# The causal mask of the last unit of a step: zeros by POOL after the exponential instead of a product on PE

## The chip, the cores and the metric

The kernel runs on one core of a Trainium2 chip. The metric is the device time of one execution in microseconds; the median of three runs of the kernel before is 407.09 us. The core's engines work side by side and meet at semaphores: PE (matrix products; PEld is its loading of weights), DVE (vector), ACT (exponentials and other functions), POOL (a second, general engine) and SP, which here issues transfers. ACT issues a few transfers too.

## What is computed

Sixteen sequences of 128 tokens of width 128 pass through two layers. The first has an attention over a context and a mixture of eight experts, the second has a causal attention over the same context and a gated network with three-valued weights. The part that matters here is the second attention, with 16 heads of width 8:

```python
scores = jnp.einsum('bhqd,bhkd->bhqk', Q, K) / np.sqrt(D_KEY).astype(np.float32)
scores = jnp.where(mask[:, None, None, :] == 0, NEG_INF, scores)
causal = jnp.triu(jnp.ones((Nq, Nk), dtype=jnp.bool_), k=1)
scores = jnp.where(causal[None, None, :, :], NEG_INF, scores)
attn = jax.nn.softmax(scores, axis=-1)
out = jnp.einsum('bhqk,bhkd->bhqd', attn, V)
```

A query may use no later key. Whether a later key's score is lowered before the exponential or its probability is set to zero after it gives the same sum, since the maximum that is subtracted is taken over permitted keys alone.

## The kernel before

Both attentions are built by one function, `attention`, with `layer` 0 or 1. One sequence is one step b of 0 to 15. Its 16 heads are four units q = 0 to 3 of four heads, and a unit's scores are one 128x512 tile. The steps are software-pipelined: in the turn of step b, PE computes the scores of b+2, the shifted scores of b, and the products with the values of b-1.

For each step the order on PE is written by hand: the transpose of the next maxima (L1016, `turn_maxima`), scores of units 0 and 1 (L967 adds the mask, L971 the heads' products), shifted scores of units 0 and 1 (L989), scores of units 2 and 3, the transpose of an earlier output (L1040), the products with the values (L1006), the output projection (L1044), shifted scores of units 2 and 3 (L989, before the fourth unit the mask product L985), and the transpose of the sums (L1034). I call the start of L1016 the end of a step, and number steps by the b of the turn.

DVE takes the row maxima of the scores (L1104, two a step), splits them into three parts (L1112, L1115), and normalises the output (L1122, L1124). In steps 6 to 17 it also prepares the tokens of the final network in pieces: variance (L114 to L124), normalising (L393), and scales (L404 to L413). In the second attention's first steps it handles the queries of the last group of sequences (L233, L262, L264). ACT takes exponentials (L1177), copies the turned maxima (L1189), the sums (L1182) and the projected rows (L1200).

POOL's order in a step is: zeros for later keys in the probabilities of units 0 and 1 (`causal`, L1259), the fill of the value tile (L1251), the addition of the projected rows to x (L1264), in some steps a root (L386), and then `causal` for the rest of the selected units, which is unit 2. The tuple `selected = (0, 1, 2)` says which units are handled so. The fourth unit, q = 3, isn't among them: PE adds a large negative number to its later keys by L985, a product of the identity with the constant tile `lower`, ahead of its four products. PE's product with the values of a selected unit waits for `causal_done`, that of another only for the exponential. `lower` is made at the start on POOL by a memset and an affine select.

Of the kernel before, what the change touches and what calls it, by code (L numbers as in the profile page):

```python
# [7 lines left out]
ALU = mybir.AluOpType  # L8
# [3 lines left out]
BF16 = mybir.dt.bfloat16  # L12
# [3 lines left out]
P = 128  # L16
# [5 lines left out]
HQ = 4  # L22
NQ = H // HQ
# [11 lines left out]
MASKED = -1e30  # L35
# [18 lines left out]
def wait(eng, sem, value):  # L54

    if isinstance(value, int) and value <= 0:
        return
    eng.wait_ge(sem, value)
# [377 lines left out]
def main_kernel(nc, t):  # L436
    with ExitStack() as ctx:
        def sb(name, shape, dt):
            return ctx.enter_context(nc.sbuf_tensor(name, shape, dt))

        c = {

            "x": sb("x_all", [P, B, D], F32), "st": sb("st_all", [P, B, 6], F32),
            "mean": sb("mean", [P, B], F32), "vareps": sb("vareps", [P, 2 * B], F32),
            "rstd": sb("rstd", [P, 2 * B], F32), "half": sb("half", [P, 2 * B], F32),
            "ident": sb("ident", [P, P], F32), "identb": sb("identb", [P, P], BF16),
            "ones": sb("ones", [P, P], F32), "magic": sb("magic", [P, 2], F32),
            "upper": sb("upper", [P, P], BF16),
            "lower": sb("lower", [P, P], BF16),
            "attn_w": sb("attn_w", [P, 2, 4, D], F32),  # L450
            "attn_bias": sb("attn_bias", [P, 2], F32),
            "row_bias": sb("row_bias", [P, 2, D], F32),
# [111 lines left out]
def context(nc, t, c):  # L564


    x_all, ident, identb, upper = c["x"], c["ident"], c["identb"], c["upper"]
    attn_w, k_rows, q_rows, ctx_t, mean, rstd = (c["attn_w"], c["k_rows"], c["q_rows"], c["ctx_t"], c["mean"], c["rstd"])
    with ExitStack() as ph:
# [67 lines left out]
        def on_gpsimd(pool):  # L637
            pool.memset(warm[:], 0.0).then_inc(ones_ready, 1)
            pool.memset(ident[:], 0.0).then_inc(made, 1)
            pool.memset(identb[:], 0.0).then_inc(made, 1)  # L640
            pool.memset(upper[:], 0.0).then_inc(made, 1)
            pool.memset(c["lower"][:], 0.0).then_inc(made, 1)
            pool.memset(c["half"][:], -0.5).then_inc(consts, 1)
            pool.memset(c["ones"][:], 1.0).then_inc(consts, 1)
            for n, value in enumerate((MAGIC, -MAGIC)):
                pool.memset(c["magic"][:, n:n + 1], value).then_inc(consts, 1)
            pool.memset(c["zero"][:], 0.0).then_inc(consts, 1)
            pool.wait_ge(made, 4)
            for tile in (ident, identb):
                pool.affine_select(out=tile[:], in_=tile[:], compare_op=ALU.not_equal, fill=1.0, base=0,  # L650
                                   pattern=[[-1, P]], channel_multiplier=1).then_inc(consts, 1)

            pool.affine_select(out=upper[:], in_=upper[:], compare_op=ALU.is_ge, fill=MASKED, base=0,
                               pattern=[[-1, P]], channel_multiplier=1).then_inc(consts, 1)
            pool.affine_select(out=c["lower"][:], in_=c["lower"][:], compare_op=ALU.is_ge, fill=MASKED, base=0,
                               pattern=[[1, P]], channel_multiplier=-1).then_inc(consts, 1)
            pool.memset(one_rows[:], 1.0).then_inc(ones_ready, 1)
            pool.wait_ge(consts, 9)

            def root(n):  # L660

                a, b = roots[n]
                pool.wait_ge(stats_step, STAT_STEPS if n == 0 else 2 * STAT_STEPS + 1)
                pool.tensor_tensor(rstd[:, a:b], c["vareps"][:, a:b], c["half"][:, a:b], ALU.pow).then_inc(stats_step, 1)

            def third(n):

                pool.wait_ge(second_ready, split_before(n) + 1)
                pool.tensor_tensor(parts[:, n, 2], rest[:, n], parts[:, n, 1], ALU.subtract).then_inc(third_ready, 1)

            pool.memset(q_rows[:].rearrange("p s h t -> p (s h t)").bitcast(U32), 0).then_inc(rows_clear, 1)
            root(0)
            third(0)
            pool.memset(c["negs"][:], 0.0).then_inc(c["cleared"], 1)
            pool.memset(c["v_aug"][:], 0.0).then_inc(c["cleared"], 1)
            pool.wait_ge(c["cleared"], 2)
            for s in range(2):
                pool.memset(c["v_aug"][:, s, :, 0:4:3, DK:DK + 1], 1.0).then_inc(c["cleared"], 1)
            root(1)
            root(2)  # L680
            for n in range(N):
                if n not in (0, FAST):
                    third(n)
# [60 lines left out]
        def on_tensor(pe):  # L744
            def turn(g):
                pe.wait_ge(xn_ready, (g + 1) * G)

                wait(pe, xt_ready, g - 1)
                for j in range(G):
                    last = pe.transpose(ps_x[:, g % 2, j * P:(j + 1) * P], xn[:, g * G + j, :], ident[:])  # L750
                last.then_inc(t_done, 1)

            def values(g):

                wait(pe, v_ready, g - 1)
                for j in range(G):
                    last = pe.matmul(ps_v[:, g % 2, j * D:(j + 1) * D], ctx_t[:, (g * G + j) * P:(g * G + j + 1) * P],
                                     attn_w[:, 0, 2, :], start=True, stop=True)
                last.then_inc(v_done, 1)

            for n, (kind, g) in enumerate(UNITS):

                if kind == "k":
                    if g == 0:
                        pe.wait_ge(wk_in, 16)
                    pe.wait_ge(ctx_in[g], 16)
                    wait(pe, copied, n - 1)
                    wait(pe, rest_ready, n - 1)
                    pe.matmul(ps_p[:, n % 2, :], attn_w[:, 0, 1, :], ctx_t[:, g * GT:(g + 1) * GT],
                              start=True, stop=True).then_inc(p_done, 1)  # L770
                else:
                    if g == 0:
                        pe.wait_ge(consts, 9)
                    turn(g)
                    if g == 0:
                        pe.wait_ge(w_in, 32)
                    values(g)
                    pe.wait_ge(xt_ready, g + 1)
                    wait(pe, copied, n - 1)
                    wait(pe, rest_ready, n - 1)  # L780
                    pe.matmul(ps_p[:, n % 2, :], attn_w[:, 0, 0, :], xn_t[:, g, :],
                              start=True, stop=True).then_inc(p_done, 1)
# [41 lines left out]
def attention(nc, t, c, layer):  # L824
# [6 lines left out]
    with ExitStack() as ph:  # L831
# [13 lines left out]

            return b < B - 2

        selected = (0, 1, 2) if layer == 1 else ()
        negs, neg_t, probs, v_aug = c["negs"], c["neg_t"], c["probs"], c["v_aug"]
        o_t, inv, o, oo_t, y = c["o_t"], c["inv"], c["o"], c["oo_t"], c["y"]  # L850
        ps_s = [psum("ps_s0_", [P, 2, W], F32)]
# [103 lines left out]
        def on_tensor(pe, beside):  # L955
# [19 lines left out]
            def shifted_scores(b, q):  # L975
                r = b % SLOTS
                n = b * NQ + q
                if q == 0:

                    wait(pe, neg_laid[r], laid(b))  # L980

                wait(pe, exp_done, n - 1)
                masked = layer == 1 and q not in selected
                if masked:
                    pe.matmul(ps_e[:, q % 2, :], identb[:], c["lower"][:].unsqueeze(1).to_broadcast([P, HQ, P]),  # L985
                              start=True, stop=False, skip_group_check=True)
                for j in range(HQ):
                    h = head(q, j)
                    last_mm = pe.matmul(ps_e[:, q % 2, j * P:(j + 1) * P], k_rows[:, r, h, :], q_rows[:, r, h, :],  # L989
                                        start=not masked, stop=True, skip_group_check=True)  # L990
                last_mm.then_inc(shifted, 1)

            def values(b, q):
                n, s = b * NQ + q, b % 2
                if q == 0:
                    wait(pe, vaug_ready, b + 1)


                    wait(pe, ot_ready, b)
                    wait(pe, negt_ready, min(b + 3, B))  # L1000
                wait(pe, exp_done, n + 1)
                if q in selected:
                    wait(pe, causal_done, b * len(selected) + selected.index(q) + 1)
                for j in range(HQ):
                    pair = v_aug[:, s, head(q, j) // 2].rearrange("p a c -> p (a c)")
                    last_mm = pe.matmul(ps_v[VW * j:VW * (j + 1), (q // 2) * P:(q // 2 + 1) * P],  # L1006
                                        pair[:, (q % 2) * VW:(q % 2 + 1) * VW], probs[:, s, q, j * P:(j + 1) * P],
                                        start=(q % 2 == 0), stop=(q % 2 == 1))
                last_mm.then_inc(pv_done, 1)
# [1036 lines left out]
```

## Time and profile before

| | |
|---|---|
| runs | 404.39, 407.43, 407.09 us; median 407.09 |
| profiled execution | 402.55 us, its span 400.8 us |
| PE busy | 339.3 us (85%) |
| DVE busy | 265.6 us (66%) |
| ACT busy | 218.4 us (54%) |
| POOL busy | 124.4 us (31%) |
| shares of the chain that ended last | PE 58%, DVE 19%, DMA 6%, SP's queue 6%, ACT 5% |
| the 48 selects L1259 on POOL | 29.9 us together |
| the 16 mask products L985 | 379 ns for one by its row's median |

The times of rows are counted from the span's start. A row in order of time gives start, length, engine, line and operation, output and inputs, how many instructions are merged in it, and in brackets how long the engine had been idle and what ended that. The matmul rows overlap, since matmuls are pipelined; what one costs PE's queue is read from start to start. The chain follows the last instruction back, at each step to what released it.

### The profile page before, as it was taken

The page shows a single profiled execution, that of the slowest core. Times are in us where ns is not written, and L with a number is a line of the kernel's source. Part 1 is how long each engine was busy: PE and PEld are TensorE (multiplying, and loading weights), DVE is VectorE, ACT ScalarE, POOL GpSimd, SP SyncE. Part 2 cuts the span into 40 slices and gives each one's busy share as a digit, 9 for nine tenths or more (in the row PEclk, how much of TensorE's full clock was granted, in tenths as well). Part 3 has the DMA queues.
Part 4 walks back from the last instruction along what each step waited for, and adds up shares of the span by engine and source line. Part 5 has one row for each costly group of instructions (what it writes and reads, how often), then busy time and mean ns, then how long its engine had stood idle before and what let it go on. Part 6 is the DMA issues. An engine that isn't in the chain of part 4 may idle for free.

```text
span 400.8 us, 9568 instructions
## 1 busy us (share of the span) xinstructions
PE 339.3 (85%) x3349; PEld 246.2 (61%) x3354; DVE 265.6 (66%) x729; ACT 218.4 (54%) x440; POOL 124.4 (31%) x195
## 2 busy tenths in 40 slices
PE   2585779999969999999999999868999999755754
PEld 0353658887743677767677776645777777523533
DVE  6676665989736644662534535476778999379894
ACT  2234346787846655444334343324666677767784
POOL 8525051153641111011010010113665656414232
PEclk9968598999998999999999999998999999987897
DMA  6648864445172003720161100023365430000111
GB/s 186 163 130 211 207 168 137 160 140 152 30 208 83 2 0 65 153 47 2 39 197 40 26 13 0 0 44 108 90 182 138 128 125 11 4 1 0 28 34 46
DMA packets 54103, 35.05 MB, mean 87 GB/s; under 512 B 38744, under 2 KB 46256, under 8 KB 54064
## 3 DMA queue, kind: packets, MB, share of 16 engines
q1 hardware_dynamic: 44032, 31.43, 28.8%
q10 hardware_dynamic: 10032, 3.10, 3.3%
q8 instruction: 24, 0.39, 0.4%
q14 instruction: 15, 0.12, 0.1%
HBM read 24.60 MB, written 9.44 MB: 85 GB/s over the span
## 4 chain that ended last, share of the span: by engine, by line
PE 58%; DVE 19%; DMA 6%; SPq 6%; ACT 5%; issue 4%; ACTq 1%; DVEq 0%
PE ps_h L1548 14%; PE ps_ym L1558 14%; DVE negs L1104 6%; PE ps_vn L1006 5%; PE ps_e L989 4%; PE ps_s L971 4%; DMA x_all<-in_x 3%; PE ps_s L967 2%; PE ps_oy L1044 2%; DMA q_rows<-q_dram 2%; SPq L136 2%; SPq L133 2%; DVE in_xh L393 1%; PE ps_oy L1034 1%; DVE gu L1811 1%
## 5 line engine op out<-in xcount | busy, mean ns | idle before, releaser
L1104 DVE TENSOR_REDUCE negs<-ps_s 128x8 f32<-128x1024 f32 x64 | 77.9, 1219 | 14.5 <-PE ps_s L971 13.9
L1177 ACT ACTIVATE probs<-ps_e 128x512 f32<-128x512 f32 x128 | 69.6, 595 | 19.5 <-PE ps_e L989 18.4
L1461 DVE SCALAR_TENSOR_TENSOR x_all<-ps_ym,c_g,x_all 128x128 f32 (+1 forms) x128 | 36.0, 344 | 63.2 <-PE ps_ym L1558 63.0
L1558 PEld LDWEIGHTS ps_ym<-w,hid 128*128 128x128 f32 x512 | 60.8, 192 | 9.2 <-issue 6.7
L1674 ACT ACTIVATE hid<-ps_h,b 128x512 f32<-128x512 f32 x64 | 43.2, 684 | 35.7 <-PE ps_h L1548 34.3
L1548 PE MATMUL ps_h<-tok_t,w 128*128 (+1 forms) x128 | 62.1, 608 | 0.3 <-ACT tok_t L1659 0.3
L1558 PE MATMUL ps_ym<-w,hid 128*128 128x128 f32 x512 | 62.2, 276 | 0.0
L971 PE MATMUL ps_s<-k_rows,q_rows 96*128 96x128 bf16 x512 | 47.5, 229 | 3.8 <-DVE rest L716 1.9
L989 PE MATMUL ps_e<-q_rows,k_rows 128*128 128x128 bf16 x512 | 44.5, 226 | 2.9 <-DMA q_rows<-neg_t 2.7
L971 PEld LDWEIGHTS ps_s<-k_rows,q_rows 96*128 96x128 bf16 x512 | 37.7, 103 | 13.4 <-issue 4.4
L989 PEld LDWEIGHTS ps_e<-q_rows,k_rows 128*128 128x128 bf16 x512 | 35.8, 102 | 7.7 <-DMA q_rows<-neg_t 3.0
L1259 POOL TENSOR_SCALAR_AFFINE_SELECT probs<-probs 128x512 f32<-128x512 f32 x48 | 29.9, 639 | 26.3 <-ACT probs L1177 25.2
L1006 PE MATMUL ps_vn<-probs,v_aug 128*32 128x128 f32 x1024 | 36.0, 282 | 0.5 <-issue 0.3
L1548 PEld LDWEIGHTS ps_h<-tok_t,w 128*128 128x128 f32 x128 | 22.6, 195 | 20.5 <-issue 14.9
L1006 PEld LDWEIGHTS ps_vn<-probs,v_aug 128*32 128x32 f32 x1024 | 26.9, 112 | 5.0 <-issue 1.3
L1251 POOL TENSOR_TENSOR v_aug<-v_all,zero 128x128 f32<-128x128 f32 x32 | 14.6, 457 | 47.7 <-PE ps_vn L1006 47.6
L967 PE MATMUL ps_s<-upper,identb 128*128 128x512 bf16 x64 | 24.8, 388 | 2.5 <-DVE x_all L1461 1.9
L1182 ACT ACTIVATE o_t<-ps_vn 128x256 f32<-128x256 f32 x32 | 12.3, 383 | 18.5 <-PE ps_vn L1006 18.5
L1122 DVE RECIPROCAL inv<-ps_oy 128x16 f32<-128x16 f32 x32 | 8.1, 254 | 20.4 <-PE ps_oy L1034 20.4
L228 POOL TENSOR_TENSOR q_rstd<-q_vareps,half 128x4 f32<-128x4 f32 x4 | 4.0, 1009 | 56.3 <-DVE q_vareps L124 56.3
L1189 ACT ACTIVATE neg_t<-ps_vn 48x128 bf16<-48x128 bf16 x32 | 8.5, 264 | 21.1 <-PE ps_vn L1016 18.9
L1949 PE MATMUL ps_tf<-ident,gr 128*128 128x128 f32 x64 | 11.7, 311 | 9.6 <-ACT gr L1889 9.6
(215 smaller groups left out, 545.0 us busy)
## 6 DMA issues: line engine op xcount, KB each, us to landing
k_rows<-k_dram SPq DMA_DIRECT2D x32, 144.0 KB
q_rows<-q_dram SPq DMA_DIRECT2D x32, 144.0 KB
k_rows<-k_dram SPq DMA_DIRECT2D x16, 288.0 KB
q_rows<-q_dram SPq DMA_DIRECT2D x16, 288.0 KB
k_dram<-parts SPq DMA_DIRECT2D x35, 128.0 KB, 2.7
w<-in_w SPq DMA_DIRECT2D x16, 128.0 KB, 2.7
q_dram<-parts SPq DMA_DIRECT2D x15, 128.0 KB, 2.2
q_dram<-parts ACTq DMA_DIRECT2D x9, 128.0 KB, 2.5
```

Source lines behind the costliest of these rows:

```text
L967: pe.matmul(ps_s[q // 2][:, q % 2, :], identb[:], c["upper"][:].unsqueeze(1).to_broadcast([P, HQ, P]), start=True, stop=False, skip_group_ ...
L971: last_mm = pe.matmul(ps_s[q // 2][:, q % 2, j * P:(j + 1) * P], q_rows[0:ROW_MAX, r, h, :], k_rows[0:ROW_MAX, r, h, :], start=(layer == 0 ...
L989: last_mm = pe.matmul(ps_e[:, q % 2, j * P:(j + 1) * P], k_rows[:, r, h, :], q_rows[:, r, h, :], start=not masked, stop=True, skip_group_c ...
L1006: last_mm = pe.matmul(ps_v[VW * j:VW * (j + 1), (q // 2) * P:(q // 2 + 1) * P], pair[:, (q % 2) * VW:(q % 2 + 1) * VW], probs[:, s, q, j * ...
L1104: dve.tensor_reduce(negs[:, b % 2, pair * PAIR:(pair + 1) * PAIR], ps_s[pair][:].rearrange("p n (h k) -> p (n h) k", h=HQ), AX_X, ALU.max, ...
L1177: act.activation(probs[:, s, q, :], ps_e[:, q % 2, :], ACT.Exp, scale=SCALE).then_inc(exp_done, 1)
L1251: pool.tensor_tensor(v_aug[:, b % 2, :, 0:4:3, 0:DK], c["v"][:, layer, b, :].rearrange("p (g n d) -> p g n d", n=2, d=DK), c["zero"][:].re ...
L1259: pool.affine_select(out=probs[:, b % 2, q, :], in_=probs[:, b % 2, q, :], compare_op=ALU.is_ge, fill=0.0, base=0, pattern=[[0, HQ], [1, P ...
L1461: dve.scalar_tensor_tensor(out=batch_of(x_all, g * G + j), in0=ps_y[:, e % 2, j * D:(j + 1) * D], scalar=c_g[:, j, e:e + 1], in1=batch_of( ...
L1548: pe.matmul(ps_h[:, m, :], w1[:, e, m * P:(m + 1) * P], tok_t[:, bass.ds(g * GT, GT)], start=True, stop=True).then_inc(h_done, 1)
L1558: last = pe.matmul(ps_y[:, e % 2, j * D:(j + 1) * D], hid[:, (e % 2) * M + m, j * P:(j + 1) * P], w2[:, e, m, :], start=(m == 0), stop=(m ...
L1674: act.activation(hid[:, (e % 2) * M + m, :], ps_h[:, m, :], ACT.Gelu, bias=b1[:, e * M + m:e * M + m + 1]).then_inc(h_ready, 1)
```

## The change

The fourth unit joins the selected ones, in the second attention only. PE's mask product is left out, and so are the tile `lower` and its two instructions at the start. POOL gets a fourth select in each of 16 steps, after that of unit 2, and the product of the fourth unit with the values waits for it.

```diff
-            "lower": sb("lower", [P, P], BF16),
...
-            pool.memset(c["lower"][:], 0.0).then_inc(made, 1)
...
-            pool.wait_ge(made, 4)
+            pool.wait_ge(made, 3)
...
-            pool.affine_select(out=c["lower"][:], in_=c["lower"][:], compare_op=ALU.is_ge, fill=MASKED, base=0,
-                               pattern=[[1, P]], channel_multiplier=-1).then_inc(consts, 1)
             pool.memset(one_rows[:], 1.0).then_inc(ones_ready, 1)
-            pool.wait_ge(consts, 9)
+            pool.wait_ge(consts, 8)
...
-        selected = (0, 1, 2) if layer == 1 else ()
+        selected = range(NQ) if layer == 1 else ()
...
-                masked = layer == 1 and q not in selected
-                if masked:
-                    pe.matmul(ps_e[:, q % 2, :], identb[:], c["lower"][:].unsqueeze(1).to_broadcast([P, HQ, P]),
-                              start=True, stop=False, skip_group_check=True)
                 for j in range(HQ):
                     h = head(q, j)
                     last_mm = pe.matmul(ps_e[:, q % 2, j * P:(j + 1) * P], k_rows[:, r, h, :], q_rows[:, r, h, :],
-                                        start=not masked, stop=True, skip_group_check=True)
+                                        start=True, stop=True, skip_group_check=True)
...
                 if q in selected:
-                    wait(pe, causal_done, b * len(selected) + selected.index(q) + 1)
+                    wait(pe, causal_done, b * len(selected) + q + 1)
```

On PE, the second half of a middle step of the second attention reads as follows before the change (`ps_e` holds shifted scores, `o_t` the sums, `negs` the maxima).

```order
L1040 MATMUL ps_oy<-ident,o 128x128
L1006 MATMUL ps_vn<-probs,v_aug 32x128 x16
L1044 MATMUL ps_oy<-attn_w,oo_t 128x128
L989 MATMUL ps_e<-q_rows,k_rows 128x128 x4
L985 MATMUL ps_e<-lower,identb 128x512
L989 MATMUL ps_e<-q_rows,k_rows 128x128 x4
L1034 MATMUL ps_oy<-ident,o_t 128x128 x2
L1016 MATMUL ps_vn<-identb,negs 128x128
```

After the change (line numbers are 8 smaller here) it reads:

```order
L1032 MATMUL ps_oy<-ident,o 128x128
L998 MATMUL ps_vn<-probs,v_aug 32x128 x16
L1036 MATMUL ps_oy<-attn_w,oo_t 128x128
L981 MATMUL ps_e<-q_rows,k_rows 128x128 x8
L1026 MATMUL ps_oy<-ident,o_t 128x128 x2
L1008 MATMUL ps_vn<-identb,negs 128x128
```

The one product with `lower` is gone and the eight products of units 2 and 3 stand together; nothing else has moved on PE.

On POOL, around a step with a root, before the change. The three selects of a row are unit 2 of one step and units 0 and 1 of the next.

```order
L1259 AFFINE_SELECT probs<-probs 128x512 x3
L1251 TENSOR_TENSOR v_aug<-v_all,zero 128x8x2x8
L1264 TENSOR_TENSOR x_all<-y,x_all 128x128
L386 TENSOR_TENSOR rstd<-vareps,half 128x4
L1259 AFFINE_SELECT probs<-probs 128x512 x3
```

After the change:

```order
L1251 AFFINE_SELECT probs<-probs 128x512 x4
L1243 TENSOR_TENSOR v_aug<-v_all,zero 128x8x2x8
L1256 TENSOR_TENSOR x_all<-y,x_all 128x128
L386 TENSOR_TENSOR rstd<-vareps,half 128x4
L1251 AFFINE_SELECT probs<-probs 128x512 x4
```

Units 2 and 3 of a step now stand next to each other ahead of the next step's units 0 and 1. DVE, ACT and SP issue what they issued.

## Rows read from the trace of the kernel before

**Rows 1.** The chain from 305 to 318 us, its shares by line.
```profile
by line: DVE negs L1104 26.9%; DVE in_xh L393 12.7%; PE ps_s L971 10.5%; PE ps_s L967 10.2%; PE ps_vn L1006 7.8%; PE ps_e L989 6.9%; DVE negs L1112 5.1%; DVE in_max L404 4.5%; PE ps_oy L1044 3.2%; DVE st_all L1134 3.1%; DVE negs L1115 2.8%;
```
**Rows 2.** Busy us by stretch (steps 4, 8): PE, PEld, DVE, ACT, POOL; clock; DMA.
```profile
290.90:295.61 4.71, 4.71 (x78) 3.77 (x76) 3.71 (x7) 3.20 (x9) 2.84 (x6) 1.00 0.63 175
310.19:315.31 5.12, 4.87 (x77) 3.70 (x75) 4.46 (x10) 3.61 (x10) 4.13 (x8) 1.00 0.42 121
```
**Rows 3.** In order of time: the ends of steps 6 and 7.
```profile
305.44 0.23 PE L1016 MATMUL ps_vn<-identb,negs 128*128 128x128 bf16 x1 [0.26 <-DVE negs L1115]
...
309.50 0.28 ACT L1200 ACTIVATE y<-ps_oy 128x128 f32<-128x128 f32 x1
309.52 0.38 PE L985 MATMUL ps_e<-lower,identb 128*128 128x512 bf16 x1
...
309.68 0.17 DVE L1115 TENSOR_TENSOR negs<-negs 128x16 f32<-128x16 f32 x1
...
309.74 0.39 PE L989 MATMUL ps_e<-q_rows,k_rows 128*128 128x128 bf16 x4
...
309.96 0.39 PE L1034 MATMUL ps_oy<-ident,o_t 128*128 128x128 f32 x2
...
310.19 0.22 PE L1016 MATMUL ps_vn<-identb,negs 128*128 128x128 bf16 x1
```
**Rows 4.** In order of time: a PE instruction right behind an ACT copy.
```profile
280.41 0.39 ACT L1182 ACTIVATE o_t<-ps_vn 128x256 f32<-128x256 f32 x1
...
280.86 0.44 PE L1034 MATMUL ps_oy<-ident,o_t 128*128 128x128 f32 x2 [0.79 <-ACT o_t L1182]
```
**Rows 5.** In order of time: POOL's first root, at the start of the kernel.
```profile
8.21 1.02 POOL L664 TENSOR_TENSOR rstd<-vareps,half 128x4 f32<-128x4 f32 x1 [0.36 <-DVE vareps L124]
```
**Rows 6.** In order of time: step 3, POOL's select, DVE's split of queries, ACT behind it.
```profile
286.05 0.63 POOL L1259 TENSOR_SCALAR_AFFINE_SELECT probs<-probs 128x512 f32<-128x512 f32 x1
...
286.99 0.69 DVE L264 TENSOR_TENSOR parts<-q_rest,parts 128x512 bf16<-128x512 f32 x1
...
288.20 0.27 ACT L1189 ACTIVATE neg_t<-ps_vn 48x128 bf16<-48x128 bf16 x1 [1.74 <-DVE parts L264]
```
**Rows 7.** One line, 262 to 360 us: durations in ns, min/median/max.
```profile
L119 DVE TENSOR_SCALAR mean<-mean x3: 171/607/607, 305.3 to 342.7; 128x4 f32<-128x4 f32 x3
```
**Rows 8.** In order of time: the beginning of step 7, POOL and DVE.
```profile
305.23 0.66 POOL L1259 TENSOR_SCALAR_AFFINE_SELECT probs<-probs 128x512 f32<-128x512 f32 x1
305.30 0.61 DVE L119 TENSOR_SCALAR mean<-mean 128x4 f32<-128x4 f32 x1
...
305.89 0.16 DVE L121 TENSOR_SCALAR vareps<-vareps 128x4 f32<-128x4 f32 x1
...
306.62 1.22 DVE L1104 TENSOR_REDUCE negs<-ps_s 128x8 f32<-128x1024 f32 x1
```
**Rows 9.** In order of time: two selects in a row, and DVE beside them.
```profile
302.35 1.24 POOL L1259 TENSOR_SCALAR_AFFINE_SELECT probs<-probs 128x512 f32<-128x512 f32 x2 [1.19 <-ACT probs L1177]
...
302.91 0.17 DVE L114 TENSOR_TENSOR mean<-st_all 128x4 f32<-128x4 f32 x1
303.00 0.60 DVE L115 TENSOR_TENSOR in_tmp<-st_all 128x4 f32<-128x4 f32 x1
```
**Rows 10.** In order of time: the end of step 0.
```profile
272.96 0.64 POOL L1259 TENSOR_SCALAR_AFFINE_SELECT probs<-probs 128x512 f32<-128x512 f32 x1 [0.46 <-ACT probs L1177]
...
273.66 0.17 DVE L1115 TENSOR_TENSOR negs<-negs 128x16 f32<-128x16 f32 x1
...
274.40 0.33 PE L239 MATMUL ps_oy<-ident,q_xn 128*128 128x128 f32 x1 [1.29 <-DVE q_xn L233]
```
**Rows 11.** In order of time: the beginning of step 9, POOL and DVE.
```profile
315.10 0.66 POOL L1259 TENSOR_SCALAR_AFFINE_SELECT probs<-probs 128x512 f32<-128x512 f32 x1
315.17 0.92 DVE L393 TENSOR_SCALAR in_xh<-x_all,mean,rstd 128x128 f32<-128x128 f32 x2
```
**Rows 12.** In order of time: the last select and the projection behind the last values.
```profile
351.65 0.63 POOL L1259 TENSOR_SCALAR_AFFINE_SELECT probs<-probs 128x512 f32<-128x512 f32 x1
...
353.35 0.49 PE L1044 MATMUL ps_oy<-attn_w,oo_t 128*128 128x128 f32 x2 [0.27 <-ACT oo_t L1194]
```

More of the change, by code:

```diff
@@ L772, in on_tensor @@
                     if g == 0:
-                        pe.wait_ge(consts, 9)
+                        pe.wait_ge(consts, 8)
                     turn(g)
```

## The prediction

> **What bounds the kernel now.** I read the views in this order: the page's busy lines for the whole, the chain of work for the second attention, the busy time by stretch for single steps, and then the rows in order of time at the ends of steps. The change touches only the second attention (about 262 to 354 us of the span) and the preparation of constants at the start. In the second attention a step ends where PE starts the transpose of the next maxima (L1016). That instruction waits for two things: PE's own queue, and L1115 on DVE. In the loaded part of the stage, from 305 to 318 us, the chain lies more with DVE than with PE: the row maxima L1104 and the normalising L393 lead it [rows 1]. Step 4 (4.71 us long) has PE busy for all of it and DVE for 3.71; step 8 (5.12 us) has PE busy for 4.87 and DVE for 4.46 [rows 2]. So there are two kinds of step. One ends on PE: step 7 ends at 310.19 with no idle before L1016, though L1115 had been done at 309.68 + 0.17 = 309.85 [rows 3]. The other ends on DVE: step 6, ending at 305.44, has PE idle for 0.26 us until L1115 [rows 3]. Of steps 6 to 13, in which DVE has statistics, normalising and scales to do beside its maxima, only 7 and 11 end on PE. Steps 2, 4 and 5, and the next to last step 14, end on PE as well.
>
> **The mask product that goes (PE).** It is one matmul of 512 columns in each of 16 steps. L985 starts at 309.52 and the next four products at 309.74, so it costs the queue 0.22 us, not the 0.38 of its row, which contains the pipeline's length [rows 3]. If every step ended on PE, this would be 16 x 0.22 = 3.5 us, which is the ceiling of the gain. It isn't reached in a single step, for this reason. What follows the scores is L1034, and that also waits for the copy L1200 on ACT, done at 309.50 + 0.28 = 309.78 [rows 3]. From the end of an ACT copy to PE's start I take 0.06: L1182 ends at 280.41 + 0.39 = 280.80 and L1034 starts at 280.86 [rows 4]. L1034 could therefore start at 309.84 to 309.86 instead of 309.96, and a step that ends on PE gains 0.10, not 0.22. Steps 2, 4, 5 and 14 give 4 x 0.10 = **-0.4 us**. Steps that end on DVE give nothing, whatever PE saves.
>
> **The mask's preparation that goes (POOL, start).** One memset and one affine select leave POOL's queue. POOL then waits 0.36 us for DVE's first variance before its root L664 [rows 5], so the cover is that wait, and the term is 0. Were it gone, the term would still be a gain of a few tenths at most.
>
> **The fourth select that comes (POOL).** Each step gets one more affine select of 128x512. The nearest row is its sister: 0.63 us [rows 6]. POOL itself has room for it, with 2.84 us busy of step 4's 4.71 and 4.13 of step 8's 5.12 [rows 2]. Behind the select in POOL's queue stand the next step's selects, the fill of v_aug and the addition of the projected rows; these wait for exponentials and copies that come later anyway. Its consumer is the product with the values, a step later. Were POOL alone concerned, the term would be 0.
>
> **What the select does to DVE.** This is the part that I think decides. While a select of POOL runs, some DVE instructions don't finish. L119, on 4 elements, takes 171 ns at its shortest and 607 at its longest [rows 7]. The long one starts at 305.30 and ends at 305.91, 0.02 us after the select that started at 305.23 [rows 8]. Where two selects follow each other (302.35 to 303.59), the first DVE instruction behind the first select slips through (L114, 0.17), and the next, L115, waits for the second select and takes 0.60 [rows 9]. The instructions that read PSUM (maxima, reciprocal, L1124) run through. Before the change a step closes with a single select, and DVE pays for it once. Afterwards it closes with a pair, as in rows 9, and the second DVE instruction that collides pays too. By place:
>
> Step 0: the third unit's select starts at 272.96 and holds the split; then L1115 (0.17) and L233 follow, and PE waits 1.29 us for L233 before L239 [rows 10]. A second select directly behind the first would keep L1115 until about 274.25 instead of 273.83: **+0.4**.
>
> Step 3: the select that starts at 286.05 ends at 286.68. The new one would run next to or just behind L262 and keep L264, which now starts at 286.99 and takes 0.69. ACT waits 1.74 us for L264 before the copy of the maxima L1189 [rows 6], and PE's values wait for that. **+0.5**, and the mask's 0.1 isn't had here.
>
> Step 7 and its twin, step 11: L119 and L120 slip through at the first select's end, and L121 (now 305.89, 0.16 long) waits for the second select, to about 306.50, 0.45 later. L1104 then starts 0.4 later than its 306.62 [rows 8]. At the step's end DVE was some 0.3 ahead of PE [rows 3] and loses that lead, but a later two-input instruction (L124) meets the next selects and pays again. I take +0.25 for each of the two steps.
>
> The beginnings of steps 9 and 13: two L393 take 0.92 us together beside one select of 0.66 [rows 11]. With a pair the second of them ends 0.4 later, and L1104 right behind it as much: +0.4 each. Together **+1.3** for the four places. At the beginnings of steps 10 and 14 L412 and L413 meet the select; L413 starts about when the second select would and slips through, I assume, as L114 does. That is 0.
>
> The last step: values of the fourth unit must now wait for its select. The third unit's select ends at 351.65 + 0.63 = 352.28, the new one at 352.92, and 8 of the products with values then follow. The next projection L1044 starts at 353.35 only, since it waits for ACT [rows 12]. That leaves **+0.05**.
>
> **The sum.** -0.4 + 0.4 + 0.5 + 1.3 + 0.05 = +1.85 us. The profiled execution took 402.55 us (span 400.8, and 1.75 around it), so it would become 404.4, a ratio of 1.0046. The median of the runs shown is 407.09, 1.1% above the profiled execution; at the same ratio it becomes **409.0 us**. About 1% is what a measurement of this kernel can tell from no change, and the runs of before themselves lie 0.75% apart.
>
> **The page's rule.** The Trainium skill, SBUF — State Buffer, Who interferes with whom, says that VectorE and GpSimd share one pair of ports as an exclusive lock, that whoever comes first holds it for a whole instruction and the other blocks fully, and that a VectorE instruction with two SBUF inputs or in a two-port mode competes for it. The trace agrees with 0.61 instead of 0.17 us [rows 7, 8]. By the rule alone each DVE instruction that meets a new select would pay up to the whole of it, which is the first rival.
>
> **Rivals.** *Slower by more than 1%: each collision at its full price.* There are 10 places: steps 0 and 3, and four from step 7 to the beginning of step 10 and again from 11 to 14 (L121, both pairs of L393, L412). At 0.63 us [rows 6] they cost 6.3 us, less 0.4 of gain: 5.9, and so 413.1. It decides from about 7 places that pay in full (4.4 us less 0.4 is 4.0, about 1%). For it: the instructions that collide stand on the DVE queue that ends these steps. Against it: each delay uses up a wait that DVE would have had at the next pair of selects, as L115 has now [rows 9]; and in rows 9 one instruction slips through. *The gain without the collision.* DVE instructions keep their turn and the selects wait for them; the seven steps that end on PE (2, 3, 4, 5, 7, 11, 14) then give between 0.10 and 0.22 each, 0.7 to 1.5 us: 405.5 to 406.4. Against it: L115's 0.60. *It moves nothing.* POOL's select falls into stretches without contending DVE instructions and PE's saving is eaten by the wait for L1200: 407.1.
>
> **Chances.** The sum with some of the collisions (+0.5 to +4 us) 0.60; full price 0.15; the gain without them 0.18; nothing moves 0.07. The likeliest alone reaches from 407.5 to 411. The range has to hold the neighbours as well, and the runs scatter by about 3 us below the median: 405.0 to 411.8. That holds the likeliest, the gain and the standstill, and leaves out most of the full price. Faster by over 1% would need more than the whole 3.5 us of the mask product: 0.03. Slower by over 1%: the full price and a little of the likeliest's upper end, 0.17. Within 1%: 0.80.
>
> **What the next profile would show.** Right: L985 gone and PE's queue 0.22 us shorter in each step, with L1034 waiting for L1200; selects in pairs at the end of each step; L121 or L120, the second L393, L264 and the L1115 of step 0 at about 0.6 us or more; steps 7 and 11 ending with PE idle until L1115. Wrong: DVE's durations as they are now and the select longer instead (over 0.66), or steps 4 and 5 shorter by 0.2, or a delay of the values behind the fourth select, which would show as idle PE before L1006.

## The result and the profile after

The changed kernel took 410.43 us (median of six runs, 408.82 to 411.04), the kernel before beside it 404.75 (402.91 to 407.43): a ratio of 1.0122 [1.0083, 1.0161]; the brackets hold a 95% interval here and below. A second set of runs gave 1.0111 [1.0056, 1.0166]. The time lies in the range of 405.0 to 411.8, but the change cost 4.5 to 5.7 us where the sum gave 1.85. The distance looks small (410.43 against 409.0) only because the forecast was scaled to a median of 407.09, and the wider set of runs of before lies at 404.75; that the time fell into the range is in part luck. By its middle the ratio belongs to "slower by over 1%", which had a chance of 0.17, though both intervals reach below 1.01.

The page of the changed kernel, busy time first, then the shares of the chain that ended last:

```profile
PE 342.7 (84%) x3333; PEld 247.6 (60%) x3338; DVE 269.9 (66%) x729; ACT 219.3 (54%) x440; POOL 133.5 (33%) x209
PE 55%; DVE 24%; DMA 8%; issue 4%; ACT 4%; SPq 3%; POOL 1%; ACTq 1%; DVEq 0%
```

POOL has 9.1 us more and DVE 4.3. PE, which lost 16 products, is busy 3.4 us longer: a first sign that the same matmuls ran longer, that is, at a lower clock. The profiled execution took 411.04 us (span 409.3).

The chain in the loaded part of the second attention, from 309 to 323 us, shares by line (it answers [rows 1]; the view ends where the line breaks off):

```profile
by line: DVE negs L1096 49.4%; DVE in_xh L393 14.2%; DVE negs L1104 7.8%; DVE st_all L1126 4.3%; DVE in_max L404 4.2%; DVE o L1116 4.2%; DVE negs L1107 3.9%; DVE vareps L121 3.8%; DVE mean L119 3.7%; PE ps_s L967 3.3%; PE ps_s L963 3.3%; DV
```

The row maxima have gone from 27% to 49%, and PE's products with the values and shifted scores are no longer among the first eleven: these steps now end on DVE, one after the other. Two names are new, L121 and L119, the statistics on 128x4 numbers.

Busy time by stretch: steps 1, 7 and 8, and the first 15 us after the start of step 14. Columns as in [rows 2]; the number behind POOL is the granted clock, the share of PE's full clock that the chip granted in the stretch.

```profile
276.51:285.13 8.62, 7.61 (x74) 5.33 (x73) 2.99 (x4) 3.52 (x8) 1.67 (x3) 0.71 0.25 70
309.69:314.85 5.16, 4.87 (x74) 3.68 (x74) 5.06 (x12) 3.32 (x9) 3.45 (x7) 1.00 0.42 132
314.85:320.02 5.17, 4.88 (x74) 3.69 (x75) 4.32 (x10) 3.33 (x9) 4.30 (x8) 1.00 0.42 112
345.85:360.85 15.00, 11.14 (x148) 7.85 (x150) 6.28 (x23) 11.11 (x26) 8.44 (x14) 0.89 0.01 2
```

Step 7 was 4.75 us and is 5.16, step 8 was 5.12 and is 5.17. The first and the last row have a clock below 1.00; they come back further down.

In order of time, the end of step 0; the beginning of step 3; step 7 from its beginning to its end; the beginning of step 9; the ends of step 13 and of the stage:

```profile
273.79 1.22 POOL L1251 TENSOR_SCALAR_AFFINE_SELECT probs<-probs 128x512 f32<-128x512 f32 x2
...
274.48 0.55 DVE L1107 TENSOR_TENSOR negs<-negs 128x16 f32<-128x16 f32 x1
...
275.60 0.47 PE L239 MATMUL ps_oy<-ident,q_xn 128*128 128x128 f32 x1 [2.56 <-DVE q_xn L233]
...
290.04 1.40 POOL L1251 TENSOR_SCALAR_AFFINE_SELECT probs<-probs 128x512 f32<-128x512 f32 x2
...
290.99 1.00 DVE L264 TENSOR_TENSOR parts<-q_rest,parts 128x512 bf16<-128x512 f32 x1
...
292.50 0.27 ACT L1181 ACTIVATE neg_t<-ps_vn 48x128 bf16<-48x128 bf16 x1 [2.04 <-DVE parts L264]
...
309.47 1.25 POOL L1251 TENSOR_SCALAR_AFFINE_SELECT probs<-probs 128x512 f32<-128x512 f32 x2
...
309.55 0.61 DVE L119 TENSOR_SCALAR mean<-mean 128x4 f32<-128x4 f32 x1
310.06 0.15 DVE L120 TENSOR_TENSOR in_tmp<-in_tmp 128x4 f32<-128x4 f32 x1
310.14 0.60 DVE L121 TENSOR_SCALAR vareps<-vareps 128x4 f32<-128x4 f32 x1
...
311.14 1.22 DVE L1096 TENSOR_REDUCE negs<-ps_s 128x8 f32<-128x1024 f32 x1
...
314.85 0.23 PE L1008 MATMUL ps_vn<-identb,negs 128*128 128x128 bf16 x1 [0.28 <-DVE negs L1107]
...
319.88 1.25 DVE L393 TENSOR_SCALAR in_xh<-x_all,mean,rstd 128x128 f32<-128x128 f32 x2
...
345.64 1.24 POOL L1251 TENSOR_SCALAR_AFFINE_SELECT probs<-probs 128x512 f32<-128x512 f32 x2
345.71 0.61 DVE L408 TENSOR_SCALAR in_scl<-in_max 128x4 f32<-128x4 f32 x1
...
347.57 0.33 PE L1032 MATMUL ps_oy<-ident,o 128*128 128x128 f32 x1 [1.01 <-DVE o L1116]
...
360.14 0.43 PE L998 MATMUL ps_vn<-probs,v_aug 128*32 128x128 f32 x8 [0.16 <-POOL probs L1251]
```

The selects stand in pairs of 1.22 to 1.40 us, and beside these pairs DVE instructions are held. In step 7, L119 ends with the first select (310.16), L120 slips through in 0.15, L121 takes 0.60 instead of 0.16 [rows 8] and ends at 310.74, with the second select (309.47 + 1.25 = 310.72). The step then ends with PE idle 0.28 until DVE; before, DVE was done first [rows 3]. In step 3 POOL waits as well: the second select of the pair of 1.40 starts while DVE's L262 runs and takes 0.82. Of the 64 selects two are that long; the median is 634 ns, as before.

The lengths of steps, in us, over all profiles (a step runs from one transpose of maxima to the next):

| | before, 3 profiles | after, 4 profiles |
|---|---|---|
| steps 0 and 1 together | 12.79, 14.93, 15.27 | 15.47, 15.20, 15.64, 15.42 |
| 2, 4, 5, each | 4.71 | 4.69 |
| 3 | 5.06 | 5.37 |
| 7 and 11 | 4.75 | 5.17 |
| 8 and 12 | 5.12 to 5.13 | 5.17 |
| 9 and 13 | 4.96 to 4.97 | 5.17 |
| 6 / 10 | 5.13 / 5.17 | 5.13 / 5.17 |
| start of step 14 to the end | 60.53, 60.53, 61.93 | 63.47, 62.12, 63.54, 63.49 |

Each of the steps 2 to 13 agrees to 0.02 us between profiles of one kernel, and together they are 1.56 us longer (60.72 against 59.14 to 59.17). The rest scatters, and the longer stretches have the lower granted clock.

### The profile page after: what moved, and what is told of

It is laid out like the page before. It is cut to its first block, busy times and chain, and to the rows that moved or that the text cites. A ratio compares the mean times of both kernels' runs of the same rounds, so it can differ in the third digit from the quotient of the medians.

```text
span 409.3 us, 9565 instructions
## 1 busy us (share of the span) xinstructions
PE 342.7 (84%) x3333; PEld 247.6 (60%) x3338; DVE 269.9 (66%) x729; ACT 219.3 (54%) x440; POOL 133.5 (33%) x209
## 4 chain that ended last, share of the span: by engine, by line
PE 55%; DVE 24%; DMA 8%; issue 4%; ACT 4%; SPq 3%; POOL 1%; ACTq 1%; DVEq 0%
PE ps_h L1540 14%; PE ps_ym L1550 14%; DVE negs L1096 8%; PE ps_vn L998 4%; PE ps_e L981 4%; PE ps_s L967 3%; DMA q_rows<-neg_t 3%; DMA x_all<-in_x 3%; DMA q_rows<-q_dram 2%; PE ps_oy L1036 2%; PE ps_s L963 2%; DVE in_xh L393 1%; PE ps_oy L1026 1%; SPq L136 1%; DVE gu L1803 1%
## 5 line engine op out<-in xcount | busy, mean ns | idle before, releaser
L1096 DVE TENSOR_REDUCE negs<-ps_s 128x8 f32<-128x1024 f32 x64 | 77.8, 1219 | 17.1 <-PE ps_s L967 16.8
L967 PE MATMUL ps_s<-k_rows,q_rows 96*128 96x128 bf16 x512 | 48.6, 233 | 3.4 <-DVE rest L712 1.9
L967 PEld LDWEIGHTS ps_s<-k_rows,q_rows 96*128 96x128 bf16 x512 | 38.7, 105 | 13.3 <-issue 4.6
L1251 POOL TENSOR_SCALAR_AFFINE_SELECT probs<-probs 128x512 f32<-128x512 f32 x64 | 39.7, 644 | 20.8 <-ACT probs L1169 19.5
L981 PE MATMUL ps_e<-q_rows,k_rows 128*128 128x128 bf16 x512 | 42.1, 227 | 4.3 <-DMA q_rows<-neg_t 3.8
L981 PEld LDWEIGHTS ps_e<-q_rows,k_rows 128*128 128x128 bf16 x512 | 34.3, 102 | 8.0 <-DMA q_rows<-neg_t 4.9
L998 PE MATMUL ps_vn<-probs,v_aug 128*32 128x128 f32 x1024 | 37.0, 286 | 1.0 <-issue 0.6
```

What stands on the lines that cost most here:

```text
L967: last_mm = pe.matmul(ps_s[q // 2][:, q % 2, j * P:(j + 1) * P], q_rows[0:ROW_MAX, r, h, :], k_rows[0:ROW_MAX, r, h, :], start=(layer == 0 ...
L1096: dve.tensor_reduce(negs[:, b % 2, pair * PAIR:(pair + 1) * PAIR], ps_s[pair][:].rearrange("p n (h k) -> p (n h) k", h=HQ), AX_X, ALU.max, ...
L1251: pool.affine_select(out=probs[:, b % 2, q, :], in_=probs[:, b % 2, q, :], compare_op=ALU.is_ge, fill=0.0, base=0, pattern=[[0, HQ], [1, P ...
```

## The experiments

**The changed kernel and the kernel before once more**, for the scatter and to have all that follows beside them.

> The changed kernel once more, for a second profile. Theory L (port lock): the steps 7 and 11 are again about 0.4 us longer than before the change, the groups of four steps about 0.65 us, whatever the clock does. Theory C (clock): in the first profile of the changed kernel PE stands at the lower clock through step 1 (276.51 to 285.13 us, 8.62 us long against 6.23) after 2.56 us of idleness ahead of L239. If that follows from the program, the second profile shows the low clock in step 1 again and a ratio of about 1.012; if it was chance, step 1 is about 6.2 to 6.5 us long here and the ratio stays the same or falls towards 1.005.

> The kernel before once more, for a second profile. Ratio 1.000 within 0.3%. Theory C as consequence of the change: PE keeps the full clock through step 1 (6.2 us), as in the first profile. Chance: step 1 stands at the low clock here too, and is 8 to 9 us long.

The changed kernel: 1.0111 [1.0056, 1.0166]. The kernel before: 0.9979 [0.9948, 1.0011]. Further executions of the changed kernel took 411.78 and 411.63 us, one of the kernel before on the same chip 406.94.

> A third profile of the changed kernel, for the clock. Theory C: steps 0 and 1 together take 15 us again (15.5 and 15.2 so far). Chance: 13 us.

> A fourth profile of the changed kernel. Theory C: steps 0 and 1 together take 15 us. Chance: 13 us. From step 14 to the end 61 us (the 60.5 of before and 0.4) if the low stretches of the last stage fall as they did before the change, 62 to 64 if they fall earlier.

> A third profile of the kernel before. Steps 0 and 1 together 12.8 to 15 us (12.8 and 14.9 so far); from step 14 to the end 60.5 us if that is the kernel's own, 62 to 64 if the place of the low stretches is chance.

What is to be learned from the profiles is in the table: step lengths 2 to 13 repeat, step 1 and the last stage do not. Step 1 in the second and the third profile of before, one fence each:

```profile
275.68:283.30 7.62, 6.83 (x75) 4.81 (x74) 2.94 (x4) 3.53 (x8) 1.68 (x3) 0.81 0.28 80
```

```profile
275.33:284.12 8.79, 8.00 (x76) 5.57 (x75) 2.80 (x4) 3.53 (x8) 1.68 (x3) 0.69 0.24 69
```

So a low clock in step 1 is nothing that the change brought: the kernel before has it in two profiles of three, and its first profile had a low stretch in step 0 alone (granted clock 0.74 there, 1.00 in step 1).

**The gain alone: no mask product, no fourth select.** Later keys of the fourth unit are left in, so this kernel leaves out part of the masking.

```diff
-                masked = layer == 1 and q not in selected
+                masked = False
```

> PE's part alone: the mask product is left out and no fourth select is made, so the later keys of the fourth unit stay unmasked. Theory L: no collision, so steps 7 and 11 stay at 4.75 us less at most 0.1, the whole is 0.4 to 0.7 us faster (0.998 to 0.999). Theory M (the missing product makes PE idle for longer, and that lowers the clock): step 1 at the low clock, 2 to 4 us slower (1.005 to 1.010).

Measured: 1.0008 [0.9978, 1.0038]. No gain can be told from the scatter. Busy time in step 7:

```profile
309.38:314.11 4.73, 4.71 (x74) 3.75 (x75) 4.23 (x11) 2.89 (x8) 2.44 (x5) 1.00 0.42 125
```

The end of that step, in order of time:

```profile
313.44 0.28 ACT L1200 ACTIVATE y<-ps_oy 128x128 f32<-128x128 f32 x1
...
313.83 0.20 PEld L1034 LDWEIGHTS ps_oy<-ident,o_t 128*128 128x128 f32 x2 [0.16 <-issue]
313.86 0.41 PE L1034 MATMUL ps_oy<-ident,o_t 128*128 128x128 f32 x2
```

The copy ends at 313.72 and PE starts at 313.86, 0.14 later. The step is 4.73 instead of 4.75: of the product's 0.22 us, 0.02 is left. The view names no releaser here ("issue"). That it is the copy, as forecast, is borne out by a later place of the same profile, where PE stands idle for longer and the releaser is named, at nearly the same lag (353.75 + 0.29 = 354.04, PE at 354.19):

```profile
353.75 0.29 ACT L1200 ACTIVATE y<-ps_oy 128x128 f32<-128x128 f32 x1
...
354.19 0.41 PE L1034 MATMUL ps_oy<-ident,o_t 128*128 128x128 f32 x2 [0.36 <-ACT y L1200]
```

The trace of the kernel before had this lag too, 0.15 behind the very copy, where I had taken 0.06 from [rows 4]:

```profile
349.77 0.29 ACT L1200 ACTIVATE y<-ps_oy 128x128 f32<-128x128 f32 x1
...
350.21 0.41 PE L1034 MATMUL ps_oy<-ident,o_t 128*128 128x128 f32 x2
```

**The cost alone: mask product kept, fourth select added.** The fourth unit is then masked twice.

```diff
-        selected = (0, 1, 2) if layer == 1 else ()
+        selected = range(NQ) if layer == 1 else ()
...
-                masked = layer == 1 and q not in selected
+                masked = layer == 1 and q == NQ - 1
...
```

> POOL's part alone: the fourth select is made and the mask product is kept as well. Theory L: groups of four steps 0.65 us longer, steps 0 and 3 each 0.3 to 0.5 us longer. If the low clock in step 1 follows from DVE's delay ahead of L239, it is here too and the ratio is 1.010 to 1.014; if it follows from the missing product (theory M), step 1 keeps its 6.2 us and the ratio is about 1.005.

Measured: 1.0072 [1.0042, 1.0103]. Busy time in steps 3 and 7:

```profile
286.76:292.13 5.37, 4.77 (x77) 3.80 (x75) 4.84 (x9) 3.08 (x9) 3.41 (x7) 1.00 0.28 68
306.68:311.85 5.17, 4.91 (x75) 3.74 (x76) 5.07 (x12) 3.33 (x9) 3.47 (x7) 1.00 0.42 132
```

The lengths are those of the changed kernel, 5.37 and 5.17, with the mask product still there. So the select makes them, and the product's removal plays no part in steps that end on DVE. On step 1's clock the two kernels fell as theory M expects: 6.24 us at 1.00 here, 8.76 at 0.69 without the product. But of all profiles without fillers, step 1 had 1.00 in two of four with the product and in none of six without it, which is too few to decide.

**The select moved away from DVE's work.** If the second select of a pair is what DVE pays for, it must vanish when the fourth select starts later, behind DVE's output of the step.

```diff
                     if exists(b):
+                        if q == NQ - 1 and b == 0:
+                            wait(pool, queries.xn_ready, (last + 1) * G)
+                        elif q == NQ - 1 and b == 2:
+                            wait(pool, queries.split_step, 2 * (last + 1))
+                        elif q == NQ - 1:
+                            wait(pool, o_step, 2 * b)
                         causal(b, q)
```

> The changed kernel, but POOL's fourth select waits until DVE has normalised the output of the turn (in step 0 until the queries are normalised, in step 2's turn until they are split). Theory L (port lock): the DVE instructions behind the third unit's select meet no second select, so steps 3, 7, 9, 11 and 13 go back to 5.06, 4.75, 4.96, 4.75 and 4.96 us within 0.1 each, and step 14 loses its 0.40; the whole is 2 us better than the changed kernel (ratio to before 1.004 to 1.008 with the low clock of step 1 still there). Only a select in the step with the root can still meet DVE, for 0.4 us in step 8 and 12. Rival (the select costs by occupying POOL, or by the wait of the values): steps stay at 5.17 us, ratio 1.011.

Measured: 1.0086 [1.0055, 1.0117]. The durations of L121 in ns, minimum, median and maximum (163/384/603 in the changed kernel):

```profile
L121 DVE TENSOR_SCALAR vareps<-vareps x4: 155/160/444, 308.0 to 366.8; 128x4 f32<-128x4 f32 x4
```

Busy time in steps 3, 7 and 8:

```profile
288.02:293.08 5.06, 4.75 (x76) 3.74 (x74) 4.55 (x9) 3.08 (x9) 3.28 (x7) 1.00 0.31 83
307.58:312.31 4.73, 4.71 (x74) 3.75 (x75) 4.23 (x11) 2.89 (x8) 3.07 (x6) 1.00 0.34 122
312.31:317.94 5.63, 4.84 (x77) 3.65 (x74) 4.97 (x10) 3.84 (x10) 5.05 (x9) 1.00 0.44 129
```

Step 8 in order of time, POOL and DVE:

```profile
313.50 2.39 POOL L1251 TENSOR_SCALAR_AFFINE_SELECT probs<-probs 128x512 f32<-128x512 f32 x4
...
314.79 1.18 DVE L393 TENSOR_SCALAR in_xh<-x_all,mean,rstd 128x128 f32<-128x128 f32 x2
...
317.35 0.53 DVE L1107 TENSOR_TENSOR negs<-negs 128x16 f32<-128x16 f32 x1
```

Steps 3 and 7 (and 9, 11, 13) are back at 5.06, 4.73 and 4.96, with the select still there: shown, the lengthening is the collision with DVE and not POOL's load. But steps 8 and 12 grow from 5.12 to 5.63. POOL's root of 1.02 us stands ahead, then four selects run in a row for 2.39 us, the two L393 beside them take 1.18, and the step's last select holds L1107 for 0.53 (its sister L1115 takes 0.17 in [rows 3]). The wait went to the steps where POOL is full.

**PE kept busy in step 0.** Between the scores and L239 of step 0 PE stands idle, and in eight of the ten profiles without the edit below a low clock in step 1 follows (the first of before and that of the select alone have 1.00). Ten products of the identity with `upper`, written where L239 then writes, fill that gap; alone, together with the late select, and (six of them) in the kernel before.

```diff
                 if layer == 1 and b == 0:
+                    for _ in range(10):
+                        pe.matmul(ps_oy[:], identb[:], c["upper"][:].unsqueeze(1).to_broadcast([P, HQ, P]),
+                                  start=True, stop=True, skip_group_check=True)
                     queries.turn(pe, last, ps_oy[:])
```

> The changed kernel with ten filler products on PE in step 0, in the idle time ahead of L239 (their results are overwritten). Theory C (step 1 runs at the low clock since PE stood idle ahead of L239): step 1 takes 6.2 to 6.5 us instead of 7.3 to 8.6, and the ratio to before falls from 1.011 by 0.003 to 0.006. Rival (the low clock comes by chance, or from elsewhere): step 1 still 7 us or more, ratio 1.010 to 1.014.

> Both edits on the changed kernel. If locks and the clock in step 1 are all of the loss apart from the last stage, the ratio to before is 0.998 to 1.002; if something else carries it, it stays above 1.004.

> The kernel before with six filler products at the same place, as a check on the filler: its step 1 was at the full clock in one profile (6.23 us) and partly low in the other (7.62). Theory C: step 1 at 6.2 to 6.5 us, ratio 0.996 to 1.000. Rival: no effect or the filler delays L239, ratio 1.000 to 1.004.

Measured: fillers alone 1.0095 [1.0061, 1.0128]; with the late select 0.9988 [0.9954, 1.0021]; in the kernel before 0.9977 [0.9943, 1.0011]. Steps 0 and 1 and the first 15 us from step 14 with the fillers alone:

```profile
268.00:274.44 6.44, 5.92 (x51) 3.66 (x52) 5.29 (x15) 3.73 (x6) 3.85 (x6) 1.00 0.32 97
274.44:280.67 6.23, 5.22 (x75) 3.69 (x73) 2.95 (x4) 3.52 (x8) 1.68 (x3) 1.00 0.29 97
341.40:356.40 15.00, 11.40 (x150) 7.70 (x150) 6.29 (x23) 11.16 (x26) 8.47 (x14) 0.89 0.01 2
```

The same steps with the late select as well:

```profile
265.58:271.64 6.06, 5.92 (x51) 3.66 (x52) 4.91 (x15) 3.72 (x6) 3.74 (x6) 1.00 0.33 103
271.64:277.87 6.23, 5.22 (x75) 3.69 (x73) 2.94 (x4) 3.52 (x8) 1.83 (x4) 1.00 0.28 97
337.92:352.92 15.00, 10.64 (x152) 6.92 (x152) 8.26 (x29) 11.64 (x27) 8.56 (x14) 1.00 0.01 2
```

With the gap filled, step 1 takes 6.23 at full clock in all four kernels with fillers, one profile each (without them in two of ten). At equal clock, 6.44 against 6.06 is the price of the collision in step 0 alone: 0.38 us. The whole time doesn't follow: the profile with the fillers alone has 12.67 us in steps 0 and 1 (the changed kernel 15.43 in the mean) but 64.31 behind step 14, where the granted clock falls to 0.89, against 60.61 with the late select as well, whose one profile is of its fastest execution (400.25). Neither edit alone brings the time back; both together bring 404.39, level with before.

**Late select, fillers, and POOL's root ahead of the fill**, against the crowd in steps 8 and 12.

```diff
+                if layer == 1 and j == 1:
+                    inputs.root(pool, g)
+                    wait(pool, inputs.stats_step, (g + 1) * (STAT_STEPS + 1))
                 if exists(b + 1):
...
-                if j == (2 if layer == 0 else 1):
+                if j == 2 and layer == 0:
...
```

> The changed kernel with the late fourth select, the filler in step 0, and POOL's root of the statistics moved ahead of the fill of v_aug in the turns that have one. Theory L: in the version without this move steps 8 and 12 took 5.63 us, since root, two selects and the next step's selects stood in a row; with it they go back to 5.12 to 5.25, at up to 0.3 us more in steps 7 and 11 (the root meets DVE's split). Ratio to before 0.995 to 0.999. Rival (the fourth select has a price wherever it stands): the loss only moves to another step, ratio 0.998 to 1.002.

Measured: 0.9997 [0.9968, 1.0026]. Step 8, and the second 15 us from step 14:

```profile
312.18:317.30 5.12, 4.84 (x76) 3.64 (x74) 4.46 (x10) 3.64 (x10) 4.08 (x9) 1.00 0.45 121
357.24:372.24 15.00, 8.83 (x35) 5.00 (x35) 13.00 (x40) 8.59 (x16) 4.17 (x7) 0.66 0.00 0
```

Steps 8 and 12 are back at 5.12, and the expected 0.3 in steps 7 and 11 did not come (4.73), though step 5 takes 4.80 instead of 4.69. Steps 2 to 13 take 59.16 us, as before (59.14 to 59.17). From the first transpose of maxima to step 14 the stage takes 74.91, the shortest of all (before 75.39 to 77.89, after 79.60 to 79.81). The last stage took 61.72 in this profile, at a clock of 0.66 in its second part, and the whole comes out level with the kernel before. So, with the fillers, the fourth select costs nothing that the interval of 0.3% or the steps show, and it brings nothing. No version beat the kernel before by more than its interval.

## Why the prediction was right or wrong

**What bounds the steps: right.** The sorting into steps that end on PE and on DVE held. Step 4 (PE) was touched by 0.02, step 6 (DVE) not at all, and of the group of 7 to 9 each step now ends on DVE at 5.17.

**The gain on PE (-0.4): right mechanism, wrong size.** It is -0.02 in each of the steps 2, 4 and 5, and -0.08 with step 14 counted likewise. The failed step is "From the end of an ACT copy to PE's start I take 0.06". The row it came from [rows 4] has the lag of one copy (L1182); the lag behind L1200 is 0.14 to 0.15, in the kernel without the product and in the trace of before. Two rows of two different copies were added as if their lag were one number. By the right row L1034 could have started at 309.92 to 309.93 instead of 309.96.

**The mask's preparation (0): right,** as far as the scatter shows: the first transpose of maxima in the first attention starts at 39.8 to 40.2 us before and at 39.5 to 40.5 after.

**Step 0 (+0.4): right,** measured 0.38 at equal clock; L1107 takes 0.55 where L1115 took 0.17 [rows 10]. Which instruction is held depends on when the pair falls: in the second profile of the changed kernel it is L1104 (0.59), with the select alone L233 (0.71). PE's wait for L233 is 2.56 instead of 1.29, and that is not all the select's: in the earlier profile PE's own scores ran at a lower clock and used up part of the wait. In the kernel without product and fourth select, at much the same clock in step 0 (0.89 against 0.87), the wait is 2.17, so the select's part is 0.39.

**Step 3 (+0.5): right in kind, +0.31.** L264 takes 1.00 instead of 0.69, and ACT waits 2.04 instead of 1.74 [rows 6].

**The two groups of four steps (+1.3): right in sum, +1.34, by parts not.** Steps 7 and 11 gave 0.42 each, not 0.25; 8 and 12 gave 0.04; 9 and 13 gave 0.21, not 0.4. The two L393 pay 0.33 (1.25, before 0.92 [rows 11]), of which 0.21 lengthens step 9. The order of collisions was as forecast: L119 held, L120 free, L121 held.

**Step 14 (0): wrong.** The step that failed is "At the beginnings of steps 10 and 14 L412 and L413 meet the select". L413 does slip through, as assumed (0.22, as before). But the pair starts at 345.64, and the instruction that meets it first is L408, ahead of the two that I had looked at. It is held by the pair's first select and takes 0.61. The kernel before has that select too, at 340.26, but there L408 had started ahead of it:

```profile
340.14 0.16 DVE L408 TENSOR_SCALAR in_scl<-in_max 128x4 f32<-128x4 f32 x1
```

L408 stands on DVE's queue ahead of L1116, for which PE's L1032 waits 1.01. From the start of step 14 to L1032 it is 1.72 us instead of 1.32, 0.40 more, in all profiles of the two kernels, and where the clocks are alike nothing behind it gives that back. In step 10 the same L408 is held as long, and the step keeps its 5.17.

**The last values (+0.05): right,** +0.03 in the second profile of the changed kernel, at the clock of before; in the first, PE waits 0.16 there for the select.

**The sum.** By the steps: -0.08 + 0.38 + 0.31 + 1.34 + 0.40 + 0.03 = 2.4 us, against the forecast 1.85. The kernel with the select alone, at 1.0072 (2.9 us, interval 1.7 to 4.2), agrees with it. The profiles differ by 5.7 us in the mean (spans of 408.7 against 403.0). Of the remaining 3.3, 0.9 lies ahead of the second attention, where both kernels issue the same instructions apart from the two that make `lower`; about 0.7 lies in steps 0 and 1, from the one profile of before in which the low stretch fell early; and about 1.7 in the stretch behind step 14. The last two go with a lower granted clock and longer rows of PE, and **the sum had no term for the clock**. That is the larger part of what was missed, and what lowers the clock stays open. The 0.9 ahead of the second attention is within the scatter: step 0 starts at 267.4 to 270.3 us after and at 268.3 to 268.9 before.

**The last stage's clock, left open.** Here are PE's rows behind step 14 in the changed kernel, in order of time, down to the first that is longer than before:

```profile
351.32 0.63 PE L1917 MATMUL ps_uf<-ident,tok_tk 128*128 128x128 f32 x4 [1.12 <-DVE tok_tk L1780]
...
352.95 0.38 PE L1932 MATMUL ps_uf<-ffn_wq,xq_t 128*128 128x512 bf16 x1 [1.01 <-ACT xq_t L1858]
...
353.92 0.42 PE L1032 MATMUL ps_oy<-ident,o 128*128 128x128 f32 x1
```

The same place in the kernel before:

```profile
345.34 0.63 PE L1925 MATMUL ps_uf<-ident,tok_tk 128*128 128x128 f32 x4 [1.10 <-DVE tok_tk L1788]
...
346.97 0.38 PE L1940 MATMUL ps_uf<-ffn_wq,xq_t 128*128 128x512 bf16 x1 [1.01 <-ACT xq_t L1866]
...
347.63 0.28 PE L1040 MATMUL ps_oy<-ident,o 128*128 128x128 f32 x1
```

L1032 takes 0.42 at the low level, and its sister L1040 takes 0.28 behind nearly the same two waits. So the idle time just ahead is the same and the clock is not. In the kernels with the fourth select and without the mask product the granted clock of these 15 us was 0.89 in five profiles of eight (three of four of the changed kernel, the late select alone, the fillers alone); in the others (before, three times; no product and no select; both; before with fillers) it was 1.00 in six of six. That the change makes a low stretch likelier here is probable by this count. By what, is not shown. It isn't decided by PE's longer wait in step 14 (1.01, before 0.45): the second profile of the changed kernel had that wait and kept 1.00, and the late select alone had 0.46 and fell to 0.89. Nor by a low clock in step 1, which the fillers alone did not have. The Trainium skill, TensorE: Matmul & The Clock Gate, Part 1, says that the array has a full and a halved clock, that activity decides between them, and that the moment varies between runs of one kernel. The profiles agree (step 1 of one kernel at 0.69, 0.81 and 1.00); for the sum this means that a low stretch belongs in the range and not in a term.

**The rivals.** *Full price* came nearest in time (5.9 us against 4.5 to 5.7 measured), but not by its mechanism. Ten collisions at 0.63 would be 6.3; the runs show the same places at 2.4 in all. What spoke against it held: of the 0.33 that the two L393 pay only 0.21 lengthens the step, and in steps 7 and 11 one instruction beside each pair goes free. *The gain without the collision* fell twice, since DVE does wait, and since the product's removal alone left the time as it was (1.0008 ± 0.003). *It moves nothing* fell with the first profile. On the rule of the Trainium skill, SBUF — State Buffer, Who interferes with whom: the trace agrees that a two-input instruction and a `tensor_scalar` are held until the select ends (L1107 0.55, L121 0.60), and that the maxima are not (L1096 1.20 to 1.23 beside selects and away from them). Its "whoever issues first" leaves open who follows when both queues are full; here DVE got one instruction in between (L120, 0.15) and was then held again (L121).

## What to carry to other kernels

Work given to an idle engine is priced by what it shares with the busy one. Such a collision costs what the held instruction delays on the queue that ends the step, so read two things: which instruction stands there, and how much lead its engine has; then move the work to a stretch in which that engine reads PSUM or waits. And before a removed instruction is counted as a gain, look for the next waiter at that very place, with the lag of that very copy, which the trace of before often has somewhere: here 0.02 of 0.22 us was left.

## What the runs showed of the hardware

The lag from an ACT copy's end to the same waiting PE instruction, L1034, was 0.06 us at L1182 and 0.15 at L1200, both in the trace of the kernel before.

Several kinds of DVE instruction that met a running select of POOL were held until it ended, small ones too: L121 on 4 elements a row took 0.60 us instead of 0.16, and L264 on 512 took 1.00 instead of 0.69. Those that read PSUM were not: L1116 took 0.29 with a select beside all of it and with none. It went the other way in step 3, where a select that started while L262 ran took 0.82 instead of 0.63.

PE's clock moved one stage of the unchanged kernel by 2.5 us from run to run (75.39 to 77.89), more than the collisions of steps 0 to 13 cost there (2.0). Six to ten products of 512 columns in the idle stretch ahead of L239 went with a clock of 1.00 in the next step in four profiles of four (6.23 us, where the changed kernel had up to 8.79), against two of ten without them. In the kernel before they won nothing that can be measured (0.9977 [0.9943, 1.0011]).
